# Packed projection, selection rows written on chip, and interleaved rows of queries and keys in a convolution and attention block

## What was changed

The rows of queries and keys are interleaved over the partitions: high and low parts alternate in steps of 2 (relative rows) and 3 (query and key rows), where each part had a block of its own. In the last image of the convolutions one product unit more stands ahead of the fifth relative round. At the start of the attention the two stores of the last rounds change places, and the selection rows of the third buffer are written by GpSimd from an on-chip row instead of by a DMA broadcast. The projection of the attention was two full float32 products over 128 rows, of which 32 per head were laid out and 8 used; now high and low parts of the 64 rows stand on 128 partitions in the faster 32-bit type, and the two products take the weights' high and low part. VectorE normalizes and splits (for the first image GpSimd normalized); loads of the weighted values shrink to the rows that are used. The diff, without aliases and most context:

```diff
@@ -56,9 +56,12 @@
 GROUP_BUFS = 3
-ROW_W, ROW_Q = (0, W), 2 * W
-ROW_H = (ROW_Q + 3 * DH, ROW_Q + 3 * DH + H // 2)
-ROW_M = ROW_H[1] + H // 2
+ROW_Q = 2 * W
+ROW_H = ROW_Q + 3 * DH
+ROW_M = ROW_H + H
+ROWS_W = [slice(part, ROW_Q, 2) for part in range(2)]
+ROWS_Q = [slice(ROW_Q + row, ROW_H, 3) for row in range(3)]
+ROWS_H = [slice(ROW_H + part, ROW_M, 2) for part in range(2)]
@@ -69,23 +72,19 @@
     for part in range(2):
-        r = ROW_W[part]
-        sp.dma_start(dst[r:r + W, :, 0, :], rel_g[0, part]).then_inc(twice_loaded, 16)
+        sp.dma_start(dst[ROWS_W[part], :, 0, :], rel_g[0, part]).then_inc(twice_loaded, 16)
     for row, qpart in enumerate((0, 0, 1)):
-        r = ROW_Q + DH * row
-        sp.dma_start(dst[r:r + DH, :, 0, :], kq_g[qpart, 1]).then_inc(twice_loaded, 16)
+        sp.dma_start(dst[ROWS_Q[row], :, 0, :], kq_g[qpart, 1]).then_inc(twice_loaded, 16)
         for half in range(2):
-            r = ROW_H[part]
-            sp.dma_start(dst[r:r + H // 2, :, half, :], rel_g[1, part, half * H // 2:(half + 1) * H // 2]).then_inc(loaded, 16)
+            sp.dma_start(dst[ROWS_H[part], :, half, :], rel_g[1, part, half * H // 2:(half + 1) * H // 2]).then_inc(loaded, 16)
     for row, kpart in enumerate((0, 1, 0)):
-        r = ROW_Q + DH * row
-        sp.dma_start(bits(keys[:])[r:r + DH], kq_g[kpart, 0]).then_inc(loaded, 16)
+        sp.dma_start(bits(keys[:])[ROWS_Q[row]], kq_g[kpart, 0]).then_inc(loaded, 16)
@@ -202,7 +201,7 @@
             with_rel(3, (("v", 2), 2), (("c0", 1), 2), (("c0", 2), 2), (("c1", 1), 2)),
-            UNITS[:4] + rel(4, 0, 8) + UNITS[4:] + rel(5, 0, 8)]
+            UNITS[:5] + rel(4, 0, 8) + UNITS[5:] + rel(5, 0, 8)]
@@ -354,8 +353,8 @@
                 pool.drain()
-                xs, ys = [[0, H // 2], [-1, W]], [[-1, H // 2], [0, W]]
-                for base, pattern in ((ROW_W[0], xs), (ROW_W[1], xs), (ROW_H[0], ys), (ROW_H[1], ys), (ROW_M, [[0, HALF]])):
+                xs, ys = [[0, H // 2], [-2, W]], [[-2, H // 2], [0, W]]
+                for base, pattern in ((ROWS_W[0].start, xs), (ROWS_W[1].start, xs), (ROWS_H[0].start, ys), (ROWS_H[1].start, ys), (ROW_M, [[0, HALF]])):
@@ -363,7 +362,7 @@
                 for h in range(HG):
-                    nc.gpsimd.tensor_copy(group.queries[0:ROW_H[0], h, 1, :], group.queries[0:ROW_H[0], h, 0, :]).then_inc(group.doubled, 1)
+                    nc.gpsimd.tensor_copy(group.queries[0:ROW_H, h, 1, :], group.queries[0:ROW_H, h, 0, :]).then_inc(group.doubled, 1)
@@ -827,7 +826,7 @@
             pool.wait_ge(doubled_loaded[j], (n // BUFS + 1) * 16 * DOUBLED)
-            nc.gpsimd.tensor_copy(qf[j][0:ROW_H[0], :, 1, :], qf[j][0:ROW_H[0], :, 0, :]).then_inc(doubled, 1)
+            nc.gpsimd.tensor_copy(qf[j][0:ROW_H, :, 1, :], qf[j][0:ROW_H, :, 0, :]).then_inc(doubled, 1)
@@ -944,15 +943,19 @@
                 load_keys(sp, kq_d, 1, kf[1], loaded[1])
+                store_relative(1)
                 load_v(sp, 1, 1)
-                store_relative(1)
                 double_queries(pool, 1, 1)
+                pool.wait_ge(rel_stored[1], 32)
+                for h in range(HG):
+                    last = nc.gpsimd.tensor_copy(kf[BUFS - 1][:, h].rearrange("p (a n) -> p a n", a=2), group.both_halves)
+                last.then_inc(built[BUFS - 1], 1)
@@ -1035,7 +1038,7 @@
                     if isinstance(n, int) and n == BUFS - 1:
-                        sp.wait_ge(built[j], 16)
+                        sp.wait_ge(built[j], 1)
@@ -1072,9 +1075,6 @@
                 sp.sem_inc(out_stored, 16)
-                sp.wait_ge(rel_stored[1], 32)
-                sp.dma_start(bits(kf[BUFS - 1][:]).rearrange("p h (a n) -> p (h a) n", a=2),
-                             group.ones_hot[:].rearrange("p (a n) -> p a n", a=1).to_broadcast([P, 2 * HG, HALF])).then_inc(built[BUFS - 1], 16)
@@ -1106,9 +1106,6 @@
                 for n in range(NG - 1):
-                    if n == NG - 2:
-                        pool.wait_ge(st_done, n * NS)
-                        first.clear_projection(pool)
@@ -1274,8 +1271,9 @@
-        self.att = [place(f"b_att{j}", [P, GROUPS, HALF], slab + 4 * KB * j) for j in range(2)]
-        self.rsb = [place(f"b_rsb{j}", [P, GROUPS, HALF], slab + 8 * KB + 4 * KB * j) for j in range(2)]
+        self.att, self.rsb = ([place(f"b_{n}{j}", [DK, HALF], slab + at * KB + 2 * KB * j) for j in range(2)]
+                              for n, at in (("att", 0), ("rsb", 4)))
+        self.att_hl = [place(f"b_att_hl{j}", [P, HALF], slab + 8 * KB + 2 * KB * j, f32r) for j in range(2)]
@@ -1283,7 +1281,8 @@
         self.wo, self.bo = place("b_wo", [P, C], slab + 45 * KB), place("b_bo", [P, C], slab + 46 * KB)
-        self.wp = place("b_wp", [P, GROUPS, DK], slab + 47 * KB)
+        self.wp_st = place("b_wp_st", [P, DK], slab + 12 * KB)
+        self.wp_hi, self.wp_lo = (place(f"b_wp_{n}", [P, 2, DK], slab + at * KB, f32r) for n, at in (("hi", 13), ("lo", 14)))
@@ -1322,10 +1321,10 @@
     def load_weighted(self, sp, n, j):
-        sp.dma_start(self.att[j][:], self.att_d[n].rearrange("g p n -> p g n")[:, :, half(j)]).then_inc(self.att_loaded[j], 16)
-        for g in range(GROUPS):
-            src = self.rsum_d[n, g].rearrange("h (a n) -> h a n", a=1)[:, :, half(j)]
-            sp.dma_start(self.rsb[j][:, g], src.to_broadcast([HG, 32, HALF])).then_inc(self.att_loaded[j], 16)
+        rows = self.att_d[n].rearrange("g (h r) n -> (g h) r n", r=32)[:, 0:DH, half(j)]
+        sp.dma_start(self.att[j][:], rows).then_inc(self.att_loaded[j], 16)
+        sums = self.rsum_d[n].rearrange("g h (a n) -> (g h) a n", a=1)[:, :, half(j)]
+        sp.dma_start(self.rsb[j][:], sums.to_broadcast([NH, DH, HALF])).then_inc(self.att_loaded[j], 16)
@@ -1349,10 +1348,8 @@
             self.load_x(sp, 0, j)
-        sp.wait_ge(self.consts, 3)
-        for g in range(GROUPS):
-            for h in range(HG):
-                sp.dma_start(self.wp[32 * h:32 * h + DH, g], self.attn_w[(g * HG + h) * DH:(g * HG + h + 1) * DH]).then_inc(self.proj_loaded, 16)
+        for i in range(2):
+            sp.dma_start(self.wp_st[DK * i:DK * (i + 1)], self.attn_w).then_inc(self.proj_loaded, 16)
@@ -1373,16 +1370,20 @@
-    def clear_projection(self, pool):
-        self.nc.gpsimd.memset(self.wp[:], 0.0).then_inc(self.consts, 1)
-
     def pool(self, pool):
-        for k in range(2):
-            pool.wait_ge(self.att_loaded[k], 16 * (1 + GROUPS))
-            self.nc.gpsimd.tensor_tensor(self.att[k][:], self.att[k][:], self.rsb[k][:], ALU.mult).then_inc(self.norm_ready, 1)
             self.nc.gpsimd.tensor_tensor(self.rstd[:, k], self.var[:, k], self.power[:], ALU.pow).then_inc(self.rstd_ready, 1)
+
+    def normalize(self, dve, n, k):
+
+        dve.wait_ge(self.att_loaded[k], 32 * n + 32)
+        self.nc.vector.tensor_tensor(self.att[k][:], self.att[k][:], self.rsb[k][:], ALU.mult)
+        dve.drain()
+        high = self.att_hl[k][0:DK]
+        self.nc.vector.tensor_copy(high, self.att[k][:])
+        dve.drain()
+        self.nc.vector.tensor_tensor(self.att_hl[k][DK:P], self.att[k][:], bits(high), ALU.subtract).then_inc(self.norm_ready, 1)
@@ -1402,6 +1403,13 @@
             nc.vector.tensor_tensor(self.w_lo[:], self.w_st[:], bits(self.w_hi[:]), ALU.subtract).then_inc(self.w_split, 1)
+
+        def split_projection():
+            dve.wait_ge(self.proj_loaded, 16 * 3)
+            both = self.wp_st[:].rearrange("p (a c) -> p a c", a=1).to_broadcast([P, 2, DK])
+            nc.vector.tensor_copy(self.wp_hi[:], both)
+            dve.drain()
+            nc.vector.tensor_tensor(self.wp_lo[:], both, bits(self.wp_hi[:]), ALU.subtract)
@@ -1458,6 +1466,9 @@
+        split_projection()
+        for k in range(2):
+            self.normalize(dve, 0, k)
@@ -1486,16 +1497,15 @@
-        def project(k, g):
-            if k == g == 0:
+        def project(k, part):
+            if k == part == 0:
                 pe.sem_inc(self.b_read, 1)
-                pe.wait_ge(self.proj_loaded, 16 * (NH + 1))
-            if g == 0:
+            if part == 0:
                 pe.wait_ge(self.b_read, b_at("proj", k) + 1)
-            m = nc.tensor.matmul(b_ps[DK:P, :], self.wp[:, g, :], self.att[k][:, g, :], start=g == 0, stop=g == GROUPS - 1)
-            if g == GROUPS - 1:
+            m = nc.tensor.matmul(b_ps, (self.wp_hi, self.wp_lo)[part][:].rearrange("p a c -> p (a c)"), self.att_hl[k][:], start=part == 0, stop=part == 1)
+            if part == 1:
@@ -1807,8 +1817,7 @@
-                            dve.wait_ge(att_loaded[k], n * (16 * (1 + GROUPS)) + 16 * (1 + GROUPS))
-                            nc.vector.tensor_tensor(att[k][:], att[k][:], rsb[k][:], ALU.mult).then_inc(norm_ready, 1)
+                            first.normalize(dve, n, k)
@@ -1888,8 +1897,8 @@
                             pe.wait_ge(b_read, n * NB + b_at("proj", k) + 1)
-                            for g in range(GROUPS):
```

(9 more changed lines are left out.)

## What the kernel has to compute

```python
k = kqv[..., :DK]; q = kqv[..., DK:2 * DK] * DKH ** (-0.5); v = kqv[..., 2 * DK:]     # DK = 64, 8 heads of 8
logits = jnp.einsum('bnid,bnjd->bnij', qf, kf)
rel_w = rel_logits_1d(qh, key_rel_w, H, W, (0, 1, 2, 4, 3, 5))
rel_h = rel_logits_1d(qh_t, key_rel_h, W, H, (0, 1, 4, 2, 5, 3))
weights = jax.nn.softmax(logits + rel_w + rel_h, axis=-1)
attn = jnp.einsum('bnij,bnjd->bnid', weights, vf)
attn = jnp.einsum('bhwc,co->bhwo', attn, attn_w) + attn_b       # the projection, 64 x 64
x = x + jnp.concatenate([conv_out, attn], axis=3)
t = t + self_attention(layer_norm(t))                           # 1024 x 1024 per image, width 128
t = t + routed_ffn(layer_norm(t))
```

## Where the time went without the edit

| What | Before |
|---|---|
| Median of 3 runs | 2121.3 us (2120.63 to 2123.63) |
| The profiled execution's own time | 2120.94 us |
| Its span in the profile | 2118.9 us |
| TensorE busy | 2019.7 us (95%) |
| VectorE busy | 1406.9 us (66%) |
| ScalarE busy | 1283.4 us (61%) |
| GpSimd busy | 255.5 us (12%) |
| Moved by DMA | 268.08 MB, mean 127 GB/s |

### One profiled run, no edit

The page is one execution under the profiler, slowest core; times in us unless marked ns, Lnnn a source line. Parts: engine busy times, 40 slices in busy tenths (PEclk is TensorE's granted clock), DMA queues, the critical chain, the costliest instruction groups (busy, mean ns, idle before and its releaser), DMA issues. The chain is left out here.

```text
span 2118.9 us, 27713 instructions
## 1 busy us (share of the span) xinstructions
PE 2019.7 (95%) x10112; PEld 1389.4 (66%) x10112; DVE 1406.9 (66%) x2075; ACT 1283.4 (61%) x2205; POOL 255.5 (12%) x277
## 2 busy tenths in 40 slices
PE   5999999987999999999999999999999969999997
PEld 4788887753445455444455446888888848888886
DVE  6776675675777777777777745666666545556655
ACT  4344444355777677777777766766666635556654
POOL 2000000002222222222222400000000000001000
PEclk9999998998999999999999999999999979999999
DMA  3334548797677777776666522333331154433341
GB/s 114 100 90 159 189 155 199 201 262 97 100 114 113 107 111 114 107 128 108 113 113 106 168 91 79 109 110 115 115 109 56 51 188 185 154 145 140 143 155 50
DMA packets 144070, 268.08 MB, mean 127 GB/s; under 512 B 23488, under 2 KB 87744, under 8 KB 139968
## 3 DMA queue, kind: packets, MB, share of 16 engines
q1 hardware_dynamic: 136128, 241.12, 47.6%
q0 software_dynamic: 7680, 25.17, 3.8%
q10 hardware_dynamic: 128, 0.03, 0.0%
HBM read 156.37 MB, written 107.24 MB: 124 GB/s over the span
## 5 line engine op out<-in xcount | busy, mean ns | idle before, releaser
L850 DVE TENSOR_REDUCE a_nmax<-a_sm 128x1 f32<-128x1024 f32 x512 | 603.4, 1219 | 193.5 <-PE a_sm L870 193.1
L1139 ACT ACTIVATE p_shared<-a_st 128x512 f32<-128x512 f32 x1024 | 556.9, 597 | 253.2 <-PE a_st L1167 252.0
L1182 PE MATMUL a_pv<-p_shared,a_va 128*32 128x512 f32 x2048 | 273.0, 606 | 0.0
L1167 PE MATMUL a_st<-a_qf,a_kf 121*128 121x512 f32 x704 | 252.1, 438 | 4.4 <-PEq L1206 3.3
L1167 PEld LDWEIGHTS a_st<-a_qf,a_kf 121*128 121x128 f32 x704 | 119.0, 189 | 197.7 <-ACT p_shared L1139 185.9
L870 PE MATMUL a_sm<-a_kf,a_qf 120*128 120x512 f32 x704 | 199.9, 401 | 1.9 <-PEq L250 1.8
L2182 DVE SCALAR_TENSOR_TENSOR x_h_lo<-x_hid,x_wts,x_h_hi 128x512 fp32r<-128x512 f32 x128 | 95.8, 750 | 140.0 <-ACT x_h_hi L2143 139.9
L2272 PE MATMUL x_h_ps<-x_v_hi,x_w 128*128 128x512 f32 x512 | 183.3, 399 | 0.0
L2286 PE MATMUL x_y_ps<-x_h_hi,x_w 128*128 128x512 f32 x512 | 180.8, 394 | 0.0
L2139 ACT ACTIVATE x_hid<-x_h_ps,x_bias 128x512 f32<-128x512 f32 x128 | 88.4, 691 | 139.7 <-PE x_h_ps L2272 139.7
L870 PEld LDWEIGHTS a_sm<-a_kf,a_qf 120*128 120x128 f32 x704 | 129.5, 190 | 38.3 <-issue 7.1
(11 more groups left out here) (302 smaller groups left out, 3414.6 us busy)
## 6 DMA issues: line engine op xcount, KB each, us to landing
x_w<-w_d SPq DMA_DIRECT2D x31, 1024.0 KB, 9.1
rel_d<-p_shared SPq DMA_DIRECT2D x12, 2048.0 KB, 11.5
a_qf<-rel_d SPq DMA_DIRECT2D x22, 512.0 KB
a_qf<-rel_d SPq DMA_DIRECT2D x44, 256.0 KB
c_xtok<-in_x SPq DMA_DIRECT2D x8, 1024.0 KB, 6.7
va_d<-c_va SPq DMA_DIRECT2D x16, 512.0 KB, 6.5
a_va<-va_d SPq DMA_DIRECT2D x32, 256.0 KB, 24.6
a_w_st<-in_L_ffn_W POOLq DMA_DIRECT2D x32, 256.0 KB, 7.6
```

Source lines behind the costliest of these rows:

```text
L850: nc.vector.tensor_reduce(nmax[:, h, t:t + 1], sm[k % 2][:], axis=AX.X, op=ALU.max, negate=True).then_inc(sm_read, 1)
L1139: nc.scalar.activation(probs[:, t % 2, h, half * HALF:(half + 1) * HALF], st[half][:], ACT.Exp).then_inc(exp_done, 1)
L1167: nc.tensor.matmul(st[half][:], kf[j][0:ROW_M + 1, h, t * P:(t + 1) * P], qf[j][0:ROW_M + 1, h, 2 * t // TT, half * HALF:(half + 1) * HALF ...
L1182: m = nc.tensor.matmul(pv[32 * h:32 * h + 32, cols], va[j][:, t, h, :], probs[:, t % 2, h, cols], start=t == 0, stop=t == TT - 1, skip_gro ...
```

## On the chip

Run time went down by 1.5%.

The changed kernel takes 2088.5 us (median of 4 runs, 2087.85 to 2089.12) against 2122.18 us before on the same chip: a ratio of 0.9845, 95% interval [0.9831, 0.9860]. The span of the profiled execution falls from 2118.9 to 2086.9 us, by 32.0 us.

| Stretch | Before | After | Difference |
|---|---|---|---|
| Start to the first logits of the attention (convolutions) | 395.7 | 383.1 | -12.6 |
| First logits to the first scores (the first pass: logits and maxima of group 1, beside the last two relative rounds) | 56.9 | 62.2 | +5.3 |
| First scores to the logits of the third group | 59.8 | 48.1 | -11.7 |
| Rest of the attention, first image in its last group | 760.9 | 758.6 | -2.3 |
| Self-attention, first to last scores | 415.0 | 405.3 | -9.7 |

What follows compares the result with a forecast made beforehand. TensorE was taken to bound the kernel in the three stretches touched. Terms of about 10 (convolutions), 12 (third group's keys), 14 (self-attention) and 0 us (first image) summed to 36 us, giving 2085 us, range 2073 to 2100.

Steps and rivals of the forecast that it cites:

- The gap in the last image of the convolutions: Last convolution image: one product unit fills TensorE's 4.4 us wait for queries and recovers some 6 us of half-speed clock; about 10 us.
- The third group's keys: Attention, third group: storing first and dropping the broadcast starts loads 10 to 15 us sooner, ending TensorE's 12.5 us wait; about 12 us.
- spreading rows over partitions should not lengthen the loads: Loads for the third group's keys: assumed to take no longer with rows spread over partitions; no gain of its own counted.
- The projection: Self-attention: two overlapping 0.40 us products replace 1.93 us, saving 1.3 us 14 times, 18 us; 14 counted for VectorE's added steps.
- The first image's projection: First image: GpSimd's multiplication moves to VectorE, and TensorE may lose its saving waiting; 0 us.
- The strongest way to a slower kernel: 13 later groups: slower loads into alternate partitions make TensorE wait 12.5 us in each; about 2245 us; slower overall given 0.04.

## Looking back

### Why the prediction was right, and where its steps were not

The change made the kernel 33.7 us faster (2122.18 to 2088.5 us, ratio 0.9845 [0.9831, 0.9860]), and 2085 us with a range of 2073 to 2100 was forecast. Three gains make up most of it, about 12 us each in the convolutions and before the third group of the attention and 10 us in the self-attention, less 5 us that the clock of TensorE took back. The sum came out near in part by luck: the convolutions and the first image gave 2.6 and 2.3 us more than forecast, the self-attention 4.3 less and the clock took 5.3, and one cause was named wrongly.

The largest single cause is the interleaving of the rows, to which the forecast gave nothing. With the rows alone put back into blocks the kernel takes 2102.31 us, 14 us more by the ratios to the kernel before (0.9919 against 0.9852 for the changed kernel run again). The packed projection put back costs about 8 us (2095.01 us), the moved product unit about 7 (2093.16 us), and the order of the two stores with the broadcast nothing (2089.0 us). The time intervals of the middle two reach the changed kernel's; the stretches that they touch, 9.4 and 9.2 us longer, decide.

1. *The gap in the last image of the convolutions, forecast at 10 us.* Right in mechanism, and measured at 12.6 us. One product unit fills the 4.4 us in which TensorE waited for ScalarE's queries, and the 20 us behind it run at full clock (1.00 in place of 0.52). With that unit alone moved back, the gap is there again and the attention starts 9.2 us later. What the forecast missed is that about half of the gain also needs the interleaved rows: with these in blocks and the new order kept, the attention starts only 5.9 us sooner than before, because TensorE waits 4.9 us in the next relative round, whose buffer is not free until a store has landed beside the loads.

2. *The third group's keys, forecast at 12 us because their loads would start sooner.* The size was right (11.7 us), the named cause was not the one that counts. The loads do start 11 us sooner than with the old order of stores and the broadcast put back. But that kernel takes 2089.0 us and shows no wait for keys, and with the interleaved rows alone in the kernel before the wait is gone too. The early start alone, with the rows in blocks, mostly moves the wait: none for keys is left, but TensorE waits 12.8 us in place of 2.3 at the end of the attention's first pass, where stores land late (20.8 us after their issue in place of 9.8). From the first logits to the third group that kernel takes 114.3 us, against 116.7 before and 110.3 in the changed kernel, whose half-speed stretch (5. below) is in it. The step that failed is "spreading rows over partitions should not lengthen the loads": it shortens them, and that is what removes the wait. From 600 to 1000 us the same 112 GB/s take 0.54 of the DMA engines' time in place of 0.72. The Trainium skill, "SBUF — State Buffer", section "Door 1: The DMA port swizzle", says that a transfer's rate depends on how many of 16 ports its partitions reach, and that two partitions 32 apart in the same half of 64 share one. By an estimate from that map, 8 neighbouring partitions of the query and key rows reach two ports, and 8 in steps of 3 reach six; the relative rows of the first axis reach eight either way, and those of the second axis four in a block and eight in steps of 2. The measured shares agree in direction: with only the steps of 3 undone the share is 0.63, between the two. No run here shows single ports, so that the ports are the reason is not shown.

3. *The projection, forecast at 14 us of 18.* Mechanism right, term too large: the self-attention gained 9.7 us. The product behind a projection starts after 0.45 us in place of 1.86, which is 19.7 us for 14 of them. But from 1290 to 1640 us 8.8 us of TensorE's waits for VectorE are new, six of 1.5 us on average, about one in each image. VectorE there waits for the load of the next image's second half, which it waited for before too (5.5 us in six waits, 7.4 now) while TensorE had work to hide it. With two steps of VectorE moved behind that load, TensorE's wait falls to 0.3 us and the self-attention to 402.5 us; then the exponential of that tile holds TensorE for 4.7 us. Issuing the load earlier by moving the residual sum made it worse, 414.0 us: VectorE then stood 15.3 us in place of 2.9 for its operand, TensorE waited 13.5 us in place of 9.7 for VectorE, and its clock fell behind two of those waits.

4. *The first image's projection, which runs inside the last group of the attention, forecast at 0.* The rest of the attention gained 2.3 us; with the projection put back 1.5 of them go.

5. *Not forecast: 5.3 us lost in the first pass of the attention.* TensorE runs from 409 to 429 us at half clock, where the kernel before ran the same work at 1.00. Ahead of it stand two waits, 0.7 us for VectorE and 0.8 us for ScalarE, while ScalarE spends 3.9 us on the selection rows of another buffer. With these rows written by GpSimd the first pass takes 57.1 us in place of 62.2 and the kernel 2082.52 us; a second kernel with that edit took 55.3 us there. That shows the lever, not the whole cause. Of the twelve traced executions in which ScalarE writes these rows nine have the stretch; the kernel before, the one with the product unit alone moved back and the one with the rows alone put back into blocks do not, though the kernel before had nearly the same two waits, 0.7 and 0.8 us. Why it kept its clock stays open.

The strongest way to a slower kernel, long loads into alternate partitions, did not come: they are shorter.

### What to carry to other kernels

Look at the DMA share beside the GB/s: a high share at a low rate may mean that the shape of the transfers, not their bytes, is the load (here 0.72 fell to 0.54 at the same 112 GB/s), and where rows go in few neighbouring partitions, spreading them is worth a trial even where no wait names a load, since stores and other loads queue beside them. A wait that is gone from its row may have moved: add up the stretch around it before its cause is called removed. Before counting a shortened product in full, look for waits on the engines it feeds that its length now hides. A gap of a few us on TensorE is to be priced with the half-speed stretch behind it, and a change that moves work around may create one elsewhere.

### What the runs showed of the hardware

Interleaving the partitions of the loads cut the DMA engines' busy share from 0.72 to 0.54 at 112 GB/s, and the landing of a 256 KB load of values that queues among them from 24.6 to 16.3 us. In the kernel before with the interleaved rows alone the two are 0.55 and 16.4 us. Stores of 2 MB beside such loads landed after 9.8 us, and after 20.8 us beside loads into blocks.

The same work with two waits of under 1 us ran at a granted clock of 1.00 in the kernel before and at 0.50 in the changed one, and in the kernel before with the rows alone at 0.50 too. The changed kernel showed it in both its traced executions, where the first pass took 62.2 and 62.3 us; the kernel before was traced once. In the self-attention, with the residual sum moved ahead, the clock fell to half behind two of TensorE's six waits for VectorE, both of 2.2 us, and stayed full behind the other four, of 2.2 to 2.5 us.
